# Pass two of a two-layer vision kernel: VectorE sums a half tile's weighted corners in the PSUM bank of their weights

## What was changed

Before, one multiply takes all four corners of a half tile, in place in G, and the three adds read two corners in G and write G; the weights of 12 tiles, then of 6, are copied to bank 7 at once. After, each half first copies its own 16 or 20 weights for a pixel to bank 7, behind an area of 5 x 96 values there. A first multiply writes corner 0 to that area, a second weights corners 1 to 3 in place in G. Two adds then sum in the area (one operand PSUM, one G), and the third writes the sum to G. The halves take turns in the one area: multiplies in the first and third place of a tile, adds in the second and fourth. The arithmetic is the same.

```diff
--- before.py
+++ after.py
@@ -1758,45 +1758,47 @@
 
         @block.vector
         def _(dve):
-            def weight_at(t):
-                return (t % WTILES) * TAPS * CORNERS
-
-            sets = [0]
-
-            def set_weights(r, t0, t1, used):
-
-                sets[0] += 1
-                if used:
-                    dve.wait_ge(S["p_mul"], 2 * used)
-                dve.tensor_copy(ps[:, BW, weight_at(t0):weight_at(t0) + (t1 - t0) * TAPS * CORNERS],
-                                M["wts"][side(r)][:, t0:t1].rearrange("p t k q -> p (t k q)")).then_inc(S["p_wset"], 1)
-                dve.wait_ge(S["p_wset"], sets[0])
+            acc = ps[:, BW, 0:(TAPS - SPLIT) * C].rearrange("p (k c) -> p k c", c=C)
+            wat = (TAPS - SPLIT) * C
 
             def corners(g, half):
                 k0, k1 = (0, SPLIT) if half == 0 else (SPLIT, TAPS)
-                return k0, k1, M["G"][:, slot(g), k0:k1]
+                rows = M["G"][:, slot(g), k0:k1].rearrange("p k (q c) -> p k q c", c=C)
+                by = ps[:, BW, wat:wat + CORNERS * (k1 - k0)].rearrange("p (k q) -> p k q", q=CORNERS)
+                return k0, k1, rows, by
 
             def multiply(g, half):
 
-                t = g % NT
+                r, t = of_tile(g)
+                at = 2 * nth(of_tile, g) + half
                 if half == 0 and g >= AHEAD:
                     dve.wait_ge(S[f"p_got{slot(g)}"], 16 * TAPS * landed(g))
-                k0, k1, rows = corners(g, half)
-                rows = rows.rearrange("p k (q c) -> p (k q) c", c=C)
-                at = weight_at(t)
-                by = ps[:, BW, at + CORNERS * k0:at + CORNERS * k1].unsqueeze(2)
-                dve.tensor_tensor(rows, rows, by.to_broadcast([P, (k1 - k0) * CORNERS, C]),
+                k0, k1, rows, by = corners(g, half)
+                n = k1 - k0
+                if at:
+                    dve.wait_ge(S["p_mul"], at)
+                    dve.wait_ge(S["p_prod"], at)
+                dve.tensor_copy(ps[:, BW, wat:wat + CORNERS * n],
+                                M["wts"][side(r)][:, t, k0:k1].rearrange("p k q -> p (k q)")).then_inc(S["p_wset"], 1)
+                dve.wait_ge(S["p_wset"], at + 1)
+                dve.tensor_tensor(acc[:, 0:n], rows[:, :, 0], by[:, :, 0:1].to_broadcast([P, n, C]),
+                                  ALU.mult).then_inc(S["p_half"], 1)
+                dve.tensor_tensor(rows[:, :, 1:], rows[:, :, 1:],
+                                  by[:, :, 1:].unsqueeze(3).to_broadcast([P, n, CORNERS - 1, C]),
                                   ALU.mult).then_inc(S["p_mul"], 1)
 
             def add_corner(g, half, q):
 
+                at = 2 * nth(of_tile, g) + half
                 if q == 1:
-                    dve.wait_ge(S["p_mul"], 2 * nth(of_tile, g) + half + 1)
+                    dve.wait_ge(S["p_mul"], at + 1)
+                dve.wait_ge(S["p_half"], (CORNERS - 1) * at + q)
+                k0, k1, rows, _ = corners(g, half)
+                n = k1 - k0
+                if q < CORNERS - 1:
+                    dve.tensor_tensor(acc[:, 0:n], acc[:, 0:n], rows[:, :, q], ALU.add).then_inc(S["p_half"], 1)
                 else:
-                    dve.wait_ge(S["p_half"], (CORNERS - 2) * (2 * nth(of_tile, g) + half) + q - 1)
-                _, _, rows = corners(g, half)
-                dve.tensor_tensor(rows[:, :, 0:C], rows[:, :, 0:C], rows[:, :, q * C:(q + 1) * C],
-                                  ALU.add).then_inc(S["p_half" if q < CORNERS - 1 else "p_prod"], 1)
+                    dve.tensor_tensor(rows[:, :, 0], acc[:, 0:n], rows[:, :, q], ALU.add).then_inc(S["p_prod"], 1)
 
             def take(w):
 
@@ -1833,8 +1835,6 @@
                 nc_, nd, ne, nf = nth(of_c, w), nth(of_d, w), nth(of_e, w), nth(of_f, w)
                 k, p = divmod(w, NCH)
                 t, sub = TILES * w + u // SUBS, u % SUBS
-                if p == 0 and u == 0 and has(k):
-                    set_weights(k, 0, WTILES, nth(of_tile, t))
                 if p == LASTP and u == 0 and has(k + 2):
                     if nc_:
                         dve.wait_ge(S["p_proj"], nc_)
@@ -1876,18 +1876,11 @@
                     residual("1", c[1], nc_, 0, Wt["b2q"][0][:], M["x_t"], x2[side(c[0])], "p_yb1", "p_x2")
                 if u == 11 and e is not None:
                     biased("e", w, Wt["b1q"][1])
-                if has(k) and t % NT == WTILES // 2 and sub == 2:
-                    set_weights(k, WTILES, NT, nth(of_tile, t))
-                if of_tile(t) is not None and sub < 2:
-                    multiply(t, sub)
-                if of_tile(t) is not None and sub in (1, 2):
-                    add_corner(t, 0, sub)
-                if of_tile(t) is not None and sub == 2:
-                    add_corner(t, 1, 1)
-                if of_tile(t) is not None and sub == 3:
-                    add_corner(t, 0, 3)
-                    add_corner(t, 1, 2)
-                    add_corner(t, 1, 3)
+                if of_tile(t) is not None and sub % 2 == 0:
+                    multiply(t, sub // 2)
+                if of_tile(t) is not None and sub % 2 == 1:
+                    for q in range(1, CORNERS):
+                        add_corner(t, sub // 2, q)
                 if e is not None and u == 5:
                     take(w)
```

## The program it belongs to

```python
def _bilinear(img, py, px):
    y0 = jnp.floor(py); x0 = jnp.floor(px)
    wy = py - y0;       wx = px - x0
    ...
    return (1 - wy_) * (1 - wx_) * v00 + (1 - wy_) * wx_ * v01 + wy_ * (1 - wx_) * v10 + wy_ * wx_ * v11
for k in range(K * K):
    i, j = (k // K, k % K)
    ...
    samp = _bilinear(x, py, px) * mask[:, k][:, None]
    out = out + jnp.einsum('bchw,oc->bohw', samp, weight[:, :, i, j])
```

## Baseline

| what | value |
|---|---|
| time, median of three runs | 18,508.96 us (18,503.32 to 18,516.95) |
| span of the profiled execution | 18,494.4 us |
| window 11,400 to 18,400 us (7,000 us of pass two): VectorE busy | 5,297.48 us |
| same window: GpSimd busy, in indirect DMA instructions | 5,379.9 us in 4,963, mean 1,084 ns |
| same window: GpSimd idle before them, put down to "issue" | 1,586.9 us, 4,908 times |
| same window: TensorE busy, granted clock | 5,396.77 us, 0.69 |
| same window: DMA engines, mean busy share | 0.59 |
| whole span: indirect DMA instructions | 5,184, 5,615.5 us busy |

### One profiled run, no edit

The page is one execution under the profiler, slowest core; times in us unless marked ns, Lnnn a source line. Parts: engine busy times, 40 slices in busy tenths (PEclk is TensorE's granted clock), DMA queues, the critical chain, the costliest instruction groups (busy, mean ns, idle before and its releaser), DMA issues. The chain is left out here.

```text
span 18494.4 us, 181487 instructions
## 1 busy us (share of the span) xinstructions
PE 14302.8 (77%) x51055; PEld 6774.5 (37%) x51055; DVE 14315.8 (77%) x17465; ACT 9047.7 (49%) x16414; POOL 12392.9 (67%) x9604
## 2 busy tenths in 40 slices
PE   7877878778778787787877747877777777787776
PEld 3333333334333333333333313333333333333333
DVE  5788788887887878878878746777777777777776
ACT  4555555555555555555555534444444444444443
POOL 3666666666666666666666636777777777777777
PEclk8888888889888898888888866667666766766776
DMA  2333333333333333333333335556565656555654
GB/s 59 90 91 94 88 88 91 93 89 88 94 91 89 90 89 94 90 87 93 88 92 91 89 81 160 172 168 175 167 174 168 174 168 174 169 173 168 174 168 143
DMA packets 1294631, 2228.80 MB, mean 121 GB/s; under 512 B 712841, under 2 KB 756125, under 8 KB 1281629
## 3 DMA queue, kind: packets, MB, share of 16 engines
q1 hardware_dynamic: 893022, 1086.35, 22.7%
q0 software_dynamic: 368640, 1076.24, 20.0%
q10 hardware_dynamic: 32256, 56.64, 1.0%
HBM read 1493.27 MB, written 271.92 MB: 95 GB/s over the span
## 5 line engine op out<-in xcount | busy, mean ns | idle before, releaser
L1497 POOL DMA_INDIRECT G<-corners,idx x5184 | 5615.5, 1083 | 1939.4 <-issue 1653.3
L1271 POOL TENSOR_TENSOR hc<-h,crep 128x768 f32<-128x768 f32 x2304 | 4177.4, 1814 | 3623.7 <-DVE h L1071 2235.0
L710 PE MATMUL ps<-hc,sel 128*96 128x512 f32 (+1 forms) x9216 | 3922.9, 554 | 624.3 <-POOL hc L1271 476.5
L1055 DVE TENSOR_TENSOR ps<-dxr,ps 128x768 f32<-128x768 f32 x2304 | 2186.8, 949 | 1497.0 <-PE ps L699 1492.1
L1071 DVE TENSOR_TENSOR_SCAN h<-decay,carry,ps 128x768 f32<-128x768 f32 x1536 | 2776.5, 1808 | 207.0 <-ACT decay L893 147.0
L1788 DVE TENSOR_TENSOR G<-G,ps 128x1536 f32<-128x1536 f32 (+1 forms) x1152 | 2239.5, 1945 | 612.6 <-DMA G<-corners,idx 612.4
L710 PEld LDWEIGHTS ps<-hc,sel 128*96 128x96 f32 x9216 | 1539.7, 182 | 2568.7 <-issue 1756.5
L893 ACT ACTIVATE decay<-dtr,a_neg 128x768 f32<-128x768 f32 x2304 | 2120.1, 926 | 262.1 <-DVE h L1071 242.0
L699 PE MATMUL ps<-bq,pick 96*128 96x512 bf16 (+1 forms) x4608 | 1272.7, 361 | 1214.9 <-DVE h L1071 907.6
L1798 DVE TENSOR_TENSOR G<-G 128x384 f32<-128x384 f32 (+1 forms) x3456 | 1967.2, 600 | 27.6
L790 PE MATMUL ps<-xcp,w_local 96*96 96x384 f32 x3456 | 1511.7, 561 | 3.3 <-ACT local_c L965 1.4
(11 more groups left out here) (216 smaller groups left out, 21667.7 us busy)
## 6 DMA issues: line engine op xcount, KB each, us to landing
crep<-c_rows SPq DMA_DIRECT2D x3072, 96.0 KB, 2.2
dtr<-rel SPq DMA_DIRECT2D x2304, 96.0 KB, 2.1
dxr<-mag SPq DMA_DIRECT2D x2304, 96.0 KB, 2.2
corners<-prow SPq DMA_DIRECT2D x1536, 72.0 KB
G<-corners,idx POOLq DMA_INDIRECT x5184
x_in<-in_x SPq DMA_DIRECT2D x32, 864.0 KB, 6.3
local_all<-local_c ACTq DMA_DIRECT2D x192, 144.0 KB, 2.4
sim<-sorted_rows SPq DMA_DIRECT2D x32, 864.0 KB, 5.9
```

The source lines that it names most:

```text
L710: m = pe.matmul(wide(BY, C)[:, a:b], Wt["sel"][:, cg, :], hc[:, v % HC, a:b], start=(v % ROUND == 0), stop=(v % ROUND == ROUND - 1))
L1055: dve.tensor_tensor(drive, dxr[:, q % 2, cg, :], drive, ALU.mult).then_inc(S["s_drive"], 1)
L1271: pool.tensor_tensor(hc[:, s % HC, :], h[:, s % HR, :], crep[:, g % CRING, :], ALU.mult).then_inc(S["s_weighted"], 1)
L1497: pool.indirect_dma_start(M["G"][:, slot(g), k, :], None, dram["tables"][side(r)], bass.IndirectOffsetOnAxis(M["idx"][side(r)][:, t, k:k + ...
```

## Forecast, written ahead of the run

GpSimd's gathers were taken to bound pass two; with GpSimd and VectorE both ending near 35 us and uneven loads, a period of 35.8 us saves 2.3 us x 192 = 440 us, thus 18,070 us, range 17,860 to 18,330.

## On the chip

The kernel now needs 1.7% less time.

The changed kernel takes 18,187.58 us (median of four runs, 18,187.0 to 18,192.17) against 18,512.96 us of the kernel before on the same chip: ratio 0.9825, 95% interval 0.9813 to 0.9837, or 325 us less. The forecast range held it, while the 440 us less that was forecast was 115 us too much.

What follows compares the result with a forecast made beforehand.

Steps and rivals of the forecast that it cites:

- What bounded the kernel: Pass two: GpSimd's gathers follow one another with 0.3 us between them and set the pace, about 38.1 us a period.
- what lengthens the gathers: VectorE's adds of two SBUF operands contend with GpSimd, lifting the gathers' mean to 1.084 us over a median of 0.946.
- the step that failed: Taking the second SBUF operand from all 18 adds of a period gives back 85% of 3.7 us, 3.1 us.
- GpSimd's relief: Gathers in pass two shorten, so GpSimd's limit falls by 3.1 us, from about 38.1 to 35.0 us a period.
- VectorE's added work: Each half gains one fixed part and a small copy with its wait, 0.35 us; six halves add 2.1 us a period.
- covered waits: The later second multiply and the moved adds should cover 1 to 2 us a period of VectorE's waits for other engines.
- VectorE's sum: VectorE's 28.8 us busy, 2.1 us added and some 5 us of waits come to 36 us a period, before covering.
- the prediction's slower case: PSUM adds 0.1 us dearer, no wait covered, 1 us for boundaries: VectorE needs 39.4 us a period, about 18,760 us; slower 0.08.
- The side it could have missed on: Strongest way to the other side: PSUM adds with their waits cost 0.1 us more each, no wait covered; about 18,760 us.

## Review

### Why the prediction was right and where it was wrong

**What bounded the kernel: right; what lengthens the gathers: right in part.** The prediction held that GpSimd's nine gathers a tile set the pace of pass two, at a median of 0.946 us and a mean of 1.084, and that what lengthens them is VectorE's adds with two operands in SBUF. With all six adds of a tile in one unbroken row the mean rose to 1.176 us and the time to 18,984.27 us; 27 x (1.176 - 1.084) us over 192 periods is 477 us, just what was lost. But the operands are not all of it. With a wait put between the adds of the two halves, and nothing else, the gathers' mean fell from 1.084 to 0.999 us and the kernel took 18,347.7 us instead of 18,506, though every add still read two operands in SBUF.

**Why the change helps: the step that failed.** The prediction put the whole relief down to taking the second SBUF operand from the adds (3.1 us a period), and took the new order only as cover for 1 to 2 us of VectorE's waits. The main cause of the 325 us is the order. With the old sums in SBUF and the old weight copies, and only multiplies and adds in the new order, the kernel took 18,217.84 us, ratio 0.9833 (0.9816 to 0.9849), which can't be told from the full change's 0.9825 (0.9813 to 0.9837). That the time fell within the forecast range is in part luck: an order counted as cover did most of what was credited to the PSUM sums.

The order does two things. Its three adds in a row depend on each other, so each waits for the one in front, and a gather is held for less long: the mean is 1.007 us. In the old order the adds of the two halves alternated and ran mostly without a gap, and a single gather took up to 3.3 us. Gaps alone, in the old order, gave 158 us. The other 140 us or so (300 - 158) go with the later multiply and the moved adds, which fill VectorE's waits for the inverse deviation: 3.3 us a period against 4.6 in the kernel with gaps alone. That split rests on comparing two kernels whose gathers are alike (1.007 and 0.999 us); it wasn't varied by itself.

**What the PSUM sums bring: mechanism right, net near nothing.** They do free the gathers: in the full change the mean is 0.958 us, and with the same instructions and the sums in SBUF it is 1.042 us and the time 18,343.09 us, 155 us more. But the split multiply and the small copies that come with them cost about 125 us (18,217.84 to 18,343.09 us when they are added to the new order with sums in SBUF). The net is 30 us by the medians, inside the uncertainty. Sums in PSUM with the old order were not run; since they free the gathers too, they might have brought much of the gain without the new order, and no run shows how much. By the Trainium skill (SBUF — State Buffer, section "SBUF: two separate sides") the port pair that the two engines share is an exclusive lock, and the loser "fully blocks"; the trace agrees, with gathers of 2.76 us beside adds of two SBUF inputs and 0.95 us beside those with one in PSUM. That section of the Trainium skill has the lock held for the whole instruction; here a single add lasted 0.6 us, while a gather beside a row of six adds took 4.27 us, so the hold can span several instructions.

**The sizes.** GpSimd's relief was forecast as 3.1 us a period and measured as 27 x (1.084 - 0.958) = 3.4. VectorE's added work was forecast as 2.1 us and measured as 31.3 - 28.9 = 2.4; its covered waits as 1 to 2 us and measured as 4.0 - 2.5 = 1.5. What was mis-sized is VectorE's sum: 28.8 us of work, 2.1 us more and some 5 us of waits made 36 us, less the covered waits. It left out the boundaries between stages, 158.5 / 175.8 = 0.9 us a period before the change and 0.6 after it, which only the prediction's slower case counted. And it left out the short gaps ahead of dependent instructions: the trace lists them ahead of the multiplies, adds and copies, and without the waits for gathers (12.2) and for issue (3.1) they are (44.8 + 40.9 - 3.1 + 37.6 + 56.2 - 12.2) / 183.7 = 0.9 us. The changed kernel's period has 31.3 us of work, 4.0 of waits for other engines (2.5 for the inverse deviation, 0.6 at boundaries), 0.9 of gaps and 0.1 for gathers, which make 36.3 of its 36.5 us. Forecast were 35.8, and 0.7 x 192 = 134 us of the forecast gain weren't there.

**Where the rest of the gathers' gain went.** GpSimd's relief of 3.4 us a period would be 650 us, and half of it was measured. The rest became wait: GpSimd stood still 338 us in the window, against 5.8 before, for the tables of the next image, which other engines write. The pace was then set, as far as the runs show, by the chain from VectorE through TensorE and ScalarE back to VectorE in the normalisations: with the small weight copies left out, VectorE had 1.1 us less work in a period, but waited 0.8 us more for the inverse deviation, and only 47 us were won.

**The side it could have missed on** (PSUM adds 0.1 us dearer each, 18,760 us) didn't happen: an add with its sum in PSUM took 0.611 us, in SBUF 0.600.

### What to carry to other kernels

Where GpSimd issues gathers all the time, look at the longest of them and at what VectorE runs beside it: a row of independent instructions with two SBUF operands could hold one gather for the whole row, and a dependency between them gave most of that time back (mean 0.999 us against 1.084, with 0.946 the median). Before crediting a change with its obvious part, run the order alone; here it gave 300 of the 325 us, and the PSUM area little more than paid for its own copies. Once an engine is freed, look for the next bound in the waits: here it was a chain of latencies, and taking 1.1 us a period off the busiest engine in it gave 0.3.

### What the runs showed of the hardware that was not expected

- The hold on GpSimd can span instructions. Six adds of 3.19 us without gaps made one gather 4.27 us long, though beside another such row one gather passed in 1.06 us and the next took 2.34; five adds of 3.48 us with a wait ahead of each let two gathers through in 0.95 us each.
- The hold may also go the other way. The biases (float16 in SBUF to float16 in SBUF, no PSUM) took 0.313 us on average in the kernel before (1,056 of them) and 0.352 in the changed one (1,089), though they are the same instructions. In the timeline of the changed kernel three of them that began beside a gather took 0.90 us:
```profile
13004.72 0.95 POOL L1497 DMA_INDIRECT G<-corners,idx  x1 [0.30 <-issue]
13005.08 0.90 DVE L1822 TENSOR_SCALAR r<-h,b1q 128x384 f16<-128x384 f16 x3
```
  Three of them took 0.77 us elsewhere, as in the trace of the kernel of six adds in a row at 13,535.50 us. But in the kernel with gaps three that began 0.06 us behind the start of a gather, at 13,518.56 us, took 0.77 us too. So whether they wait for gathers is open; it wasn't tested.
- With the first multiply writing to SBUF and the weights copied for each half, the gathers' mean was 1.042 us, against 1.007 with the same order, one multiply and no such copies. No run tells which of the added instructions does it.
